# Key latents of a cross-attention made inside the self-attention loop, and masks and scales beside its output projection

## The diff under test

- Context, key weights, cosines and sines are loaded in `segment_attention`. In the step with chunk 1 of each pair, PE makes the 128 latents of one sequence of 256 keys (four plain float32 matmuls); in the step with chunk 2 it turns them (two transposes) and makes the rotary keys (one float32 matmul). Results go through the existing PSUM tile `ad_ps[0]`, are divided by ACT, DVE and POOL into two parts each, and are stored to HBM.
- The mask (16 tiles, three POOL instructions each) and the weight scales are made in `attention_output`, which loads no context any more.
- The stage `latents` is gone. `cross_attention` loads the divided latents in four loads of 1536 KB, X in four of 1024 KB and the Hadamard matrix in two of 512 KB.

```diff
 # segment_attention, PE
+            def latents_of(g, p):
+                pe.wait_ge(context_loaded, 16 * (p + 1))
+                pe.wait_ge(ad_read, 2 * g - 1)
+                for k in range(KD):
+                    mm = pe.matmul(ad_ps[0][:, 0:KEYS], wkv[:, k, :], context[:, k, :],
+                                   start=(k == 0), stop=(k == KD - 1))
+                mm.then_inc(kv_done, 1)
+            def turned_latents(g, p):
+                pe.wait_ge(kv_split, p + 1)
+                pe.wait_ge(ad_read, 2 * g - 1)
+                for t in range(2):
+                    pe.transpose(ad_ps[0][:, t * P:(t + 1) * P], kv[:, t * P:(t + 1) * P], ident[:, :])
+                pe.matmul(ad_ps[0][:, KEYS:], wkv[:, KD, :], kv[:, :], start=True,
+                          stop=True).then_inc(turned_done, 1)
...
                 mm.then_inc(den_done, 1)
+                if c == 1:
+                    latents_of(g, p)
+                if c == 2:
+                    turned_latents(g, p)
...
+                    if h == 0 and c == 1:
+                        pe.wait_ge(kv_split, p + 1)
+                    if h == 0 and c == 2:
+                        pe.wait_ge(rotated, p + 1)
+                        pe.wait_ge(turned_split, p + 1)
                     for t in range(CT):
                         mm = pe.matmul(ad_ps[h][:, tok], ...)
 # ACT, after the projections Q and the first half of K
+                if c == 1:
+                    act.wait_ge(kv_done, pair_of[0] + 1)
+                    act.activation(kv[:, :], ad_ps[0][:, 0:KEYS], ACT.Copy)
+                    act.activation(parts_of_seq[:, 0, :], ad_ps[0][:, 0:KEYS], ACT.Copy).then_inc(kv_hi, 1)
+                if c == 2:
+                    act.wait_ge(turned_done, pair_of[0] + 1)
+                    act.activation(parts_of_seq[:, 2, :], ad_ps[0][:, 0:KEYS], ACT.Copy).then_inc(turned_hi, 1)
 # DVE, between the two halves of sigma(K)
+                    sigma(g + 1, K, (0,))
+                if c == 1:
+                    dve.wait_ge(kv_hi, pair_of[0] + 1)
+                    dve.tensor_tensor(parts_of_seq[:, 1, :], ad_ps[0][:, 0:KEYS], ..., ALU.subtract).then_inc(kv_split, 1)
+                if c == 2:
+                    dve.wait_ge(turned_hi, pair_of[0] + 1)
+                    rotate_keys(pair_of[0])        # three multiplications out of ad_ps[0]
+                    dve.tensor_tensor(parts_of_seq[:, 3, :], ad_ps[0][:, 0:KEYS], ..., ALU.subtract).then_inc(turned_split, 1)
+                if nxt:
+                    sigma(g + 1, K, (1,))
 # attention_output, POOL
+            for t in range(TILES):
+                pool.tensor_tensor(away[:, :], kio[:, :], middle[:, t:t + 1].to_broadcast([P, KEYS]), ALU.add)...
+                pool.tensor_tensor(away[:, :], away[:, :], away[:, :], ALU.mult)...
+                pool.tensor_scalar(T["mask"][:, t, :], away[:, :], (LOOKBACK / 2.0) ** 2, NEG, ALU.is_gt, ALU.mult)...
-def latents(nc, d, T, X, x1, F, sums):
...
 # cross_attention, SP
+            load_latents(0)
+            sp.dma_start(piece[:, :], d["hadamard"][:, 0:PIECE]).then_inc(h_loaded, 16)
+            load_latents(1)
             place_low(0)
+            load_chunk(0)
+            load_latents(2)
+            load_chunk(1)
+            load_latents(3)
+            load_chunk(2)
+            load_chunk(3)
+            sp.wait_ge(h_copied, 1)
+            sp.dma_start(piece[:, :], d["hadamard"][:, PIECE:]).then_inc(h_loaded, 16)
             over_steps(sp, step)
 # cross_attention, PE, at the head of each step
+                pe.wait_ge(lat_loaded[c], 16)
```

More of the change, by code:

```diff
@@ L42 @@
 PIECE = 2 * D * FF // P // PIECES
+KEYS = 256
+SEQS = TOKENS // KEYS
+LOOKBACK = 8
+X_SCALE = float(np.float32(1.0) / np.sqrt(np.float32(192.0)))
 ATT_SCALE = float(np.float32(128.0) ** np.float32(-0.5))
@@ L194, in heads_of, with segment_attention @@
     return attT.rearrange("(p c) d h t -> p h d c t", c=CHUNKS)
-def segment_attention(nc, X, ident, xT, w_raw, raw_loaded, d, consts_loaded, attT, head_raw, head_loaded, sums):
+def segment_attention(nc, X, ident, xT, w_raw, raw_loaded, d, consts_loaded, attT, head_raw, head_loaded, sums, latents):
     with ExitStack() as ctx:
@@ L245, in segment_attention @@
         piece = sb("piece", [P, PIECE])
+        wkv = sb("wkv", [P, KD + 1, P])
+        rope = [sb(n, [P, KEYS]) for n in ("cos", "sin")]
+        context = sb("context", [P, KD, KEYS])
+        kv = sb("kv", [P, KEYS])
+        rot, rot_swap, kr = (sb(n, [P, KEYS]) for n in ("rot", "rot_swap", "kr"))
+        parts_of_seq = sb("parts_of_seq", [P, 6, KEYS], F32R)
         bank = [psum("bank0"), psum("bank1")]
@@ L287, in segment_attention @@
         piece_loaded, piece_summed = sem("piece_loaded"), sem("piece_summed")
+        wkv_loaded, context_loaded, kv_done, kv_hi = sem("wkv_loaded"), sem("context_loaded"), sem("kv_done"), sem("kv_hi")
+        kv_split, turned_done, turned_hi = sem("kv_split"), sem("turned_done"), sem("turned_hi")
+        turned_split, rotated = sem("turned_split"), sem("rotated")
+        kr_sum, kr_hi, kr_split, parts_stored = sem("kr_sum"), sem("kr_hi"), sem("kr_split"), sem("parts_stored")
         lone = {n: sem("lone_" + n) for n in ("dve", "pool")}
@@ L301, in is_start @@
             return isinstance(g, int) and g == 0
[L303 to L310, removed]
         def changes_weights(c, p):
@@ L345, in load_piece, with load_context, store_parts @@
                 sp.dma_start(piece[:, :], d["ternary"][p]).then_inc(piece_loaded, 16)
+            def load_context(p):
+                if not is_start(p):
+                    sp.wait_ge(kv_done, p)
+                sp.dma_start(context[:, :, :], d["ctxT"][p]).then_inc(context_loaded, 16)
+            def store_parts(p):
+                sp.wait_ge(kr_split, p + 1)
+                sp.dma_start(latents[p], parts_of_seq[:, :, :].bitcast(F32)).then_inc(parts_stored, 16)
             load_piece(0)
+            sp.dma_start(wkv[:, :, :], d["wkv"]).then_inc(wkv_loaded, 16)
+            for x, n in zip(rope, ("cos", "sin")):
+                sp.dma_start(x[:, :], d[n]).then_inc(wkv_loaded, 16)
+            load_context(0)
             with sp.Fori(0, PAIRS - 1) as p:
@@ L352, in _ @@
                     store(CHUNKS * p + c)
+                    if c == 1:
+                        load_context(p + 1)
+                store_parts(p)
                 load_piece(p + 1)
@@ L359, in _ @@
                 store(g)
+            store_parts(PAIRS - 1)
+            sp.wait_ge(parts_stored, 16 * PAIRS)
             sp.wait_ge(att_stored, 16 * STEPS)
@@ L385, in step @@
                 p = pair_of[0]
+                if c == 3:
+                    rotary_keys(p)
                 ahead = changes_weights(c, p)
@@ L393, in step, with rotary_keys @@
                     rest_of_weight(2, p)
+            def rotary_keys(p):
+                pool.wait_ge(rotated, p + 1)
+                alone(pool, lone["pool"])
+                pool.tensor_tensor(kr[:, :], rot[:, :], rot_swap[:, :], ALU.add).then_inc(kr_sum, 1)
+                pool.wait_ge(kr_sum, p + 1)
+                alone(pool, lone["pool"])
+                pool.tensor_copy(parts_of_seq[:, 4, :], kr[:, :]).then_inc(kr_hi, 1)
+                pool.wait_ge(kr_hi, p + 1)
+                pool.tensor_tensor(parts_of_seq[:, 5, :], kr[:, :], parts_of_seq[:, 4, :].bitcast(F32),
+                                   ALU.subtract).then_inc(kr_split, 1)
             def rest_of_weight(i, p):
@@ L547, in _, with rotate_keys @@
                 sigma(0, kind)
+            def rotate_keys(p):
+                half = P // 2
+                cos, sin = rope
+                top, bottom = slice(0, half), slice(half, P)
+                if not is_start(p):
+                    dve.wait_ge(kr_sum, p)
+                dve.tensor_tensor(rot[:, :], ad_ps[0][:, KEYS:], cos[:, :], ALU.mult)
+                dve.tensor_tensor(rot_swap[top, :], ad_ps[0][bottom, KEYS:], sin[top, :], ALU.mult)
+                dve.tensor_tensor(rot_swap[bottom, :], ad_ps[0][top, KEYS:], sin[bottom, :],
+                                  ALU.mult).then_inc(rotated, 1)
             def step(g, c, nxt):
@@ L570, in step @@
                     sigma(g + 1, Q)
-                    sigma(g + 1, K)
+                    sigma(g + 1, K, (0,))
+                if c == 1:
+                    dve.wait_ge(kv_hi, pair_of[0] + 1)
+                    dve.tensor_tensor(parts_of_seq[:, 1, :], ad_ps[0][:, 0:KEYS],
+                                      parts_of_seq[:, 0, :].bitcast(F32), ALU.subtract).then_inc(kv_split, 1)
+                if c == 2:
+                    dve.wait_ge(turned_hi, pair_of[0] + 1)
+                    rotate_keys(pair_of[0])
+                    dve.tensor_tensor(parts_of_seq[:, 3, :], ad_ps[0][:, 0:KEYS],
+                                      parts_of_seq[:, 2, :].bitcast(F32), ALU.subtract).then_inc(turned_split, 1)
+                if nxt:
+                    sigma(g + 1, K, (1,))
```

(134 more changed lines are left out.)

190 lines of the change are left out of this document (9 added, 181 removed).

## The program it belongs to

```python
# cross-attention; kv is the context, 8 sequences of 256 keys in the kernel's layout
kv_c = kv @ W_kvc                     # latents: 512 -> 128
k_rope = _rope(kv_c @ W_kr, lk)       # rotary keys, 64 wide
q_c = q @ W_dq
scores = (q_nope . (kv_c @ W_uk) + q_rope . k_rope) / sqrt(192)
good = (k_ids <= qs) & (k_ids >= qs - LOOKBACK)      # qs: one id per query
attn = softmax(where(good, scores, NEG))
out = (attn @ (kv_c @ W_uv)) @ W_o
# feed-forward: each weight matrix has one scale, clip(mean(|w|), 1e-5)
```

## Where the time went without the edit

| | |
|---|---|
| time, median of 3 | 1980.97 us (1979.35 to 1984.89) |
| profiled execution, its own time | 1982.47 us |
| span of the profile | 1980.4 us |
| PE busy | 1806.7 us (91%) |
| DVE, ACT, POOL busy | 59%, 49%, 27% |
| mean granted TensorE clock | 0.966 |
| HBM read, written | 70.60 MB, 25.17 MB |

### Profiler output for the unedited kernel

One profiled execution on the slowest core, in us unless ns is written; L12 is line 12 of the kernel. 1 busy time (PEld: TensorE's weight loads), 2 busy tenths in 40 slices (PEclk: granted clock), 3 DMA queues, 4 the chain that ended last, 5 costly groups with the idle time before them and its releaser, 6 DMA issues. The chain is left out here.

```text
span 1980.4 us, 31961 instructions
## 1 busy us (share of the span) xinstructions
PE 1806.7 (91%) x10689; PEld 1542.9 (78%) x10702; DVE 1169.6 (59%) x3050; ACT 975.5 (49%) x2325; POOL 539.2 (27%) x459
## 2 busy tenths in 40 slices
PE   4999999999999999699975799999999999967876
PEld 3899999999999999588864688788888888755664
DVE  7444444444444444666546577777777777755885
ACT  3454545455545554533314445554545454426773
POOL 0232323232323232000000243433434434213432
PEclk9999999999999999799987899999999999978997
DMA  4201011110101020255413011010110110000000
GB/s 162 97 23 64 21 74 38 47 64 21 64 21 64 21 76 31 85 170 169 127 41 125 11 51 46 16 45 21 40 49 12 49 46 14 24 0 1 27 27 33
DMA packets 40562, 104.81 MB, mean 53 GB/s; under 512 B 5056, under 2 KB 6720, under 8 KB 38720
## 3 DMA queue, kind: packets, MB, share of 16 engines
q1 hardware_dynamic: 40512, 104.17, 15.5%
HBM read 70.60 MB, written 25.17 MB: 48 GB/s over the span
## 5 line engine op out<-in xcount | busy, mean ns | idle before, releaser
L1338 POOL TENSOR_TENSOR head_raw<-head_raw,x_rr 128x512 f32<-128x512 f32 x128 | 133.2, 1040 | 258.9 <-DVE x_rr L1431 258.9
L554 DVE CUSTOM_DVE_ANT_0 a_prob<-a_s,a_mask 128x128 f32<-128x128 f32 x256 | 59.1, 286 | 199.3 <-PE a_s L626 197.4
L1374 ACT ACTIVATE head_raw<-head_raw,x_nb 128x256 f32<-128x256 f32 x256 | 128.3, 502 | 85.6 <-DVE x_nb L1457 79.4
L53 PE MATMUL a_bank<-a_wv_hi,xT_hi 128*128 128x256 f32 x512 | 146.0, 285 | 0.0
L55 PE MATMUL a_bank<-a_wv_hi,xT_lo 128*128 128x256 f32 x512 | 143.9, 281 | 0.0
L54 PE MATMUL a_bank<-a_wv_lo,xT_hi 128*128 128x256 f32 x512 | 142.4, 278 | 0.0
L533 DVE SCALAR_TENSOR_TENSOR a_sk<-a_e,a_sk 128x256 f32<-128x256 f32 x64 | 28.3, 442 | 178.2 <-ACT a_sk L454 178.2
L382 POOL TENSOR_TENSOR a_prob<-a_prob,a_rr 128x512 f32<-128x512 f32 x64 | 66.6, 1041 | 235.3 <-DVE a_rr L566 235.3
L473 ACT ACTIVATE a_prob<-a_prob,a_nb 128x128 f32<-128x128 f32 x256 | 99.2, 389 | 58.9 <-DVE a_nb L559 58.9
L453 ACT ACTIVATE a_e<-a_bank 128x256 f32<-128x256 f32 x128 | 48.9, 382 | 157.0 <-PE a_bank L55 157.0
L1452 DVE CUSTOM_DVE_ANT_0 head_raw<-x_s,t_mask 128x256 f32<-128x256 f32 x256 | 98.5, 422 | 37.4 <-PE x_s L55 24.7
(11 more groups left out here) (298 smaller groups left out, 5648.2 us busy)
## 6 DMA issues: line engine op xcount, KB each, us to landing
attT<-a_att SPq DMA_DIRECT2D x32, 512.0 KB, 2.6
head_raw<-attT SPq DMA_DIRECT2D x16, 1024.0 KB, 6.2
head_raw<-in_xw SPq DMA_DIRECT2D x8, 1024.0 KB, 7.1
x_qr<-x_rot_swap SPq DMA_DIRECT2D x128, 64.0 KB, 2.0
X<-in_x SPq DMA_DIRECT2D x4, 1024.0 KB, 8.8
raw_q<-in_wq SPq DMA_DIRECT2D x8, 512.0 KB, 5.2
raw_k<-in_wk SPq DMA_DIRECT2D x8, 512.0 KB, 6.0
raw_v<-in_wv SPq DMA_DIRECT2D x8, 512.0 KB, 6.8
```

Of the source, the lines that this page charges most:

```text
L53: pe.matmul(out, lh, rh, start=first, stop=False)
L554: ins = dve.tensor_tensor_reduce(prob[:, h, t, :], s_ps[h][:, t * P:(t + 1) * P], mask[:, :], 1.0, -3e38, ALU.add, ALU.max, mx[:, h, t:t + 1])
L1338: pool.tensor_tensor(prob[:, t], prob[:, t], rr[:, t, :].unsqueeze(2).to_broadcast([P, 2, KEYS]), ALU.mult).then_inc(p_ready, 1)
L1374: ins = act.activation(prob[:, t, h, :], prob[:, t, h, :], ACT.Exp, bias=nb[:, t, h:h + 1], scale=X_SCALE, accum_out=rs[:, t, h:h + 1])
```

## Measured

Faster: a run takes 1.2% less time than it did.

The changed kernel takes 1958.62 us (median of 4 executions, 1957.98 to 1959.95), beside 1981.68 us (1979.35 to 1984.89, 4 executions) for the kernel before: a ratio of 0.9884, 95% interval 0.9872 to 0.9897, 23.1 us less. The profiled execution took 1959.95 us, with a span of 1958.2 us.

The account below looks back on a forecast made before the run. It took PE as full in the self-attention, where work is added, and the removed stage as overlapping with nothing: 1981 - 51 (stage) + 21.6 (PE) + 2 (waits) + 4.5 (queue) = 1958 us, range 1947 to 1971 us.

Parts of the forecast that it names:

- a stage in which nothing overlapped was removed: Between output projection and cross-attention: nothing overlaps with the stage, so its whole 52.2 us go but one change; saves 51 us.
- one change of stage: Between output projection and cross-attention: about 1.2 us of the 52.2 us stays.
- PE's added work is paid in full: Self-attention, PE's slices at 9: five float32 matmuls and two transposes cost 2.7 us a pair, 21.6 us over 8 pairs.
- a float32 matmul of 256 columns as twice one of 128 columns: Self-attention, PE: score matmuls of 128 columns take 0.24 us each, so one of 256 columns is about 0.49 us.
- New waits on the divisions: Self-attention, chunk 2: PE's values matmul waits for the last of four added DVE instructions; 0.25 us a pair, 2 us.
- A backlog in the queue at the start of the cross-attention: Cross-attention's start: second chunk's small copies stand behind 7 MB of loads, some 24 us, mostly hidden by step 0; 4.5 us.
- the queue's rate: Cross-attention's start: 7 MB of X and latents load at the X load's rate, 4096 KB in 13.6 us.
- Mask and scales cost nothing: Mask and scales, moved to the output projection, go to an idle POOL and to gaps, and cost nothing.

## Review

### Why the prediction was right

The prediction was 1958 us; 1958.62 us was measured. The direction, the size and the main cause were right. That it came within 1 us was luck: some of the smaller terms were wrong, and their errors nearly cancelled.

- **Main cause: a stage in which nothing overlapped was removed.** It was said that the stage between the output projection and the cross-attention saves its whole length but one change of stage, 51 us. Measured: 52.2 us became 1.14 us, 51.1 us less (the 1.2 us that the prediction left for the change of stage had no row behind it, and came out right). PE was busy for only 26.1 of the 52.2 us, at a granted clock of 0.70. With the mask alone taken out of it the stage stayed at 51.2 us, and some 44 us of that were the latents' own chain (dividing the context, product, turning, rotation, one chunk after the other).
- **PE's added work is paid in full, because PE is full there.** Right. Without the five matmuls and two transposes a pair, and with all else of the change kept, the self-attention's loop took 726.6 us, against 745.6 us with them and 727.2 us before the change, and the kernel took 1938.31 us. The term was mis-sized: 21.6 us was said, 18.4 us came in the loop. The step was to take a float32 matmul of 256 columns as twice one of 128 columns (2 x 0.24 = 0.49 us). Four of them moved what follows by 1.68 us, 0.42 us each; the three others took 0.66 us where 0.75 us was said.
- **New waits on the divisions, 2 us.** Wrong, they are zero. The 2 us were put on PE waiting for DVE's four new instructions in every pair. The profile after shows no wait of PE for them, and with the matmuls alone left out the loop was back at its old length. The four instructions of 0.42 us, 1.7 us together, had room in the 3.2 us in which DVE was idle there before.
- **A backlog in the queue at the start of the cross-attention, 4.5 us.** Right in kind. The second step's scores were 2.5 us late (42.6 us after the stage's first product, 40.1 us before the change), 1.69 us of it a wait for the small copies. With the large loads issued behind those copies the scores came at 40.2 us and the stage was 1.2 us shorter (the kernel took 1955.22 us, an interval that overlaps the changed kernel's). Over the whole stage the change added 1.5 us, so the size was too high. One likely reason: 4096 KB in 13.6 us, 308 GB/s, was taken as the queue's rate, but the trace after moves 386 to 422 GB/s for some 17 us on end there. That this makes the difference was not tested.
- **Mask and scales cost nothing.** Right for the mask in the median, as far as the intervals tell: with the mask work left out the kernel took 1958.49 us; the scales were not tested alone. It is a risk all the same: in the profiled execution of the changed kernel DVE lost 3.1 us to POOL and the output projection took 218.5 us, where it took 214.2 to 216.1 us in the four other profiles of changed kernels.
- **Not in the sum:** 1.8 us at the end of the self-attention, where the next stage now waits for the last store of latents as well (the first product of the next stage came 14.8 us after the last product of values, 13.1 us before; the last store is issued at 827.11 us, takes 4.2 us to land, and the next stage begins at 831.7 us), 0.8 us at the start, and 3.0 us in the feed-forward, none of whose instructions changed; the cause of those two is open.

In short, with the profiled executions' numbers: -51.1 for the stage, +18.4 for PE, +1.5 for the cross-attention, +0.8 and +1.8 at the ends of the self-attention, +3.4 for the output projection (contention in that execution) and +3.0 for the feed-forward (cause open), together the 22.2 us between the spans. The prediction's terms for PE and the queue were too high by 3 us each, and its 2 us of waits did not come: 8 us too much, against 9 us of terms that it did not have. That these two sums are alike is luck.

### What to carry to other kernels

A stage that all engines enter and leave together, with a chain through four engines in it and PE half idle, is worth its whole length, and its work may be put where PE is full: PE's work there is paid in full (19.0 us here, which is what leaving it out gave back to the loop), but the divisions and copies that go with it can be free in the other engines' gaps. Price PE's additions by how far they move what follows, per shape, and not by scaling another shape. After dropping a stage look at the queue: loads that had its length to land now stand ahead of whatever the next stage needs first.

### What the runs showed of the hardware

**POOL and DVE exclude each other on some instructions, and which of them loses is not fixed by the program.** The same sixteen DVE instructions, each with two inputs in SBUF, took 9.73 us while a POOL cast of 16 columns stood for 13.70 us, and 12.83 us where POOL's instructions got in between (median 0.88 us each, where they are 0.70 us in the other execution). Moving the mask to POOL at that place made the kernel before 3.9 us slower in the median; in the changed kernel, leaving the mask work out gave nothing back.

**The same feed-forward takes 213.1 to 217.9 us**, over the eight profiled kernels, none of which changes an instruction of it. It took 213.1 to 215.9 us in the three with the stage of the latents and 216.1 to 217.9 us in the five without it. The two groups do not overlap, so part of the 3.0 us in the balance may belong to the change after all; no run settles it. The granted TensorE clock differs in the first part of the feed-forward. Its first 37.9 us, and the rest, before the change (PE, PEld, DVE, ACT and POOL busy, then the granted clock, DMA share and GB/s):

```profile
1767.30:1805.20 37.90, 23.12 (x110) 16.95 (x111) 14.19 (x33) 18.41 (x30) 6.12 (x4) 0.77 0.00 0
1805.20:1980.00 174.80, 132.52 (x903) 99.69 (x914) 132.05 (x304) 107.16 (x163) 62.69 (x29) 0.93 0.07 25
```

and after:

```profile
1742.10:1780.00 37.90, 23.28 (x96) 17.15 (x96) 14.14 (x31) 15.36 (x26) 5.16 (x4) 0.72 0.00 1
1780.00:1958.00 178.00, 134.36 (x915) 101.05 (x928) 133.98 (x306) 110.36 (x167) 62.70 (x29) 0.92 0.06 24
```

With as much PE busy time, the first stretch has 96 matmul records at a granted clock of 0.72 and 110 at 0.77; each is a mixture of the two levels of 1.2 and 2.4 GHz after a stretch in which PE waited for the other engines. That the clock makes the difference was not tested. Within the groups the spread is 2.8 and 1.8 us in code that no edit touches, and that is a reason not to read a cause into 3 us of a single profile.
